# k and v projected for the two token tiles on 64 rows of the array each, with their weights loaded twice

## The chip, the cores and the metric

The kernel runs on the 8 cores of one Trainium2 chip, one batch element to a core, all with the same program and no traffic between them. The metric is the device time in microseconds of the slowest core. The engines are called as in the profile: PE is TensorE (PEld its weight loads), DVE is VectorE, ACT is ScalarE, POOL is GpSimd, and SP is the engine whose queue issues most of the transfers (ACT's queue issues the rest).

## What is computed

One transformer layer on x of 8 x 256 x 256: attention with 16 heads of width 16, whose k and v come out of a latent of 64, then layer norm, a gated feed-forward with integer weights, and layer norm again. What the change touches is the start:

```python
q = x @ Wq
c_kv = x @ Wkv_down                # 256 tokens x 64
k = c_kv @ Wk_up                   # 64 -> 256, 16 heads of 16
v = c_kv @ Wv_up                   # 64 -> 256
q[..., 4:], k[..., 4:] = rope(q[..., 4:]), rope(k[..., 4:])
weights = softmax(causal(q @ k.T / 4))
x = layernorm(x + weights @ v)
x = layernorm(x + down(silu(gate(x)) * up(x)))
```

All of it is in float32 (or an equivalent split into two parts).

## The kernel before

Each core holds 256 tokens as two token tiles of 128. Every engine has its own program, written out by hand in the order in which it runs, and semaphores tie them together; there is no scheduler. The order of TensorE at the start is: 8 warm-up matmuls, c (L545, from x and wkv_down, which is stored twice side by side, so that c stands on rows 0 to 63 and once more on rows 64 to 127), 2 warm-up matmuls, `project_q(0)`, `project_k(0)`, `project_q(1)`, `project_k(1)`, where the halves are heads 0 to 7 and 8 to 15, and then the turning (transposing) of q and k half by half with `turn_q` and `turn_k`.

`project_k` (L561) multiplies c for each token tile by k's weights on all 128 rows. The weights fill rows 0 to 63 of wkv_sb only; rows 64 to 127 are set to zero by VectorE (L356, semaphore rest_set), so the second copy of c adds nothing. v is made in the same way (L691), much later, between `turn_less(0)` and `scores(3)`.

Behind each half of q and k, VectorE's `rotate` multiplies by the cosine and sine tables (rope_sb), GpSimd's `add_swapped` (L225) adds the swapped pairs, TensorE turns the result and ScalarE copies it out of PSUM (L263 for q, L287 and L291 for k).

Then come units of two heads. `scores(u)` (L613, L616) writes the scores of a unit on 32 rows of the array for each head; VectorE takes the maxima of each unit (L386, 4 operations) and writes them beside q; `turn_less(g)` (L627) turns q with its maxima for a group of two units; ScalarE copies that to less_t (L273); `scores_t(u)` (L643, L646) makes the scores a second time, transposed and with the maximum taken off; ScalarE takes the exponential (L268), and GpSimd masks (L237). ScalarE's order around v is: the copy of less_t, the copy of v to v_aug (L296), a look at up_w (L281), the exponential of unit 0. `weigh(g)` (L661) multiplies by v. Then come the first norm, the feed-forward (L740, L751) and the second norm.

PSUM has eight banks: first4 is four of them and the two tensors back two each. q's halves use banks 0 and 2 of first4, k's halves bank 1 of first4 and the second bank of back[1], and v that bank again. So `scores(0)` in banks 0 and 1 waits for the rotation of k's first half (turned[1] at 2), and `scores(1)` in banks 2 and 3 for that of q's second half.

Transfers: SP issues x, the rope table and k's and v's weights together (64 rows of 512 columns), then waits for x, and issues gate_w, up_w, down_w (1 MB each) and the rest (L186 to L198). ScalarE's queue brings wkv_down and the two halves of wq. GpSimd converts the three big weights (L218) between its other work.

## Time and profile before

| what | us |
|---|---|
| median of three runs | 54.66 |
| lowest and highest of them | 52.99, 54.9 |
| the profiled execution | 53.4 |
| its span, slowest core (core 4) | 51.5 |
| PE, PEld busy | 43.2, 31.6 |
| DVE, ACT, POOL busy | 33.7, 29.2, 15.2 |

The span runs from the first to the last instruction of a core; the profiled execution's own time is 1.9 us more. The spans of the eight cores lie between 50.1 and 51.5 us. Busy times are sums over the whole span; what a change is worth is read from the stage in which it stands, from the chain of work that ended last and from the waits there. All rows shown below are of core 4, and times in them count from the start of its span.

### The profile page before, as it was taken

What the parts mean: (1) busy time and instruction counts of PE and PEld (TensorE: products, weight loads), DVE (VectorE), ACT (ScalarE), POOL (GpSimd) and SP (SyncE); (2) the same over time, 40 slices, a digit from 0 to 9 for tenths busy, and PEclk for the clock granted to TensorE, in tenths of its full rate; (3) what the DMA queues carried; (4) which work ended last, traced back from release to release, by engine and by line L of the source; (5) the groups of instructions that cost most, each with busy time, mean ns of one, the idle gap of its engine ahead of it and who ended that gap; (6) DMA issues with size and microseconds to landing.
All of it is one profiled execution on the core that took longest, in us unless ns stands there. A gap on an engine that the chain in (4) does not pass through costs nothing.

```text
span 51.5 us, 1092 instructions; the slowest of 8 cores (50.1 to 51.5 us)
## 1 busy us (share of the span) xinstructions
PE 43.2 (84%) x382; PEld 31.6 (61%) x382; DVE 33.7 (65%) x142; ACT 29.2 (57%) x60; POOL 15.2 (29%) x30
## 2 busy tenths in 40 slices
PE   2997999988889969898999989989999999991000
PEld 1331769855657949596555434348999999990000
DVE  1880003950996597966899989681588885559930
ACT  0180020052596997589979795973678866950400
POOL 5400000799929359956708100000000000000000
PEclk9999999999999999999999999999999999999999
DMA  0389339999999960000000000000000000000033
GB/s 0 72 248 204 108 35 248 337 369 391 297 260 322 329 185 0 0 0 0 0 13 0 0 0 0 0 0 0 0 0 6 13 0 0 0 13 0 0 102 102
DMA packets 3766, 4.71 MB, mean 91 GB/s; under 512 B 752, under 2 KB 3184, under 8 KB 3760
## 3 DMA queue, kind: packets, MB, share of 16 engines
q1 hardware_dynamic: 3200, 4.23, 27.3%
q10 hardware_dynamic: 560, 0.39, 3.0%
q8 instruction: 4, 0.07, 0.5%
q14 instruction: 2, 0.02, 0.1%
HBM read 4.36 MB, written 0.26 MB: 90 GB/s over the span
## 4 chain that ended last, share of the span: by engine, by line
PE 65%; DVE 15%; DMA 8%; ACT 4%; issue 2%
PE back L740 16%; DVE negated L386 9%; DMA wd_sb<-wkv_down 8%; PE first L751 7%; PE first L661 6%; PE first L536 6%; PE back L545 4%; PE first L553 3%; PE first L616 3%; PE first L613 3%; PE back L627 3%; PE first L669 2%; PE back L643 2%; PE back L691 2%; DVE z L516 2%
## 5 line engine op out<-in xcount | busy, mean ns | idle before, releaser
L386 DVE CUSTOM_DVE_ANT_0 negated<-first,mask_sb 128x128 f32<-128x128 f32 (+1 forms) x32 | 9.3, 353 | 3.6 <-PE first L616 3.6
L268 ACT ACTIVATE pex<-back 128x768 f32<-128x768 f32 x8 | 6.3, 807 | 1.0 <-PE back L646 1.0
L740 PE MATMUL back<-x1t_high,w_high 128*128 128x256 f32 x32 | 6.5, 285 | 0.1
L740 PE MATMUL back<-x1t_low,w_high 128*128 128x256 f32 x32 | 6.5, 286 | 0.0
L218 POOL TENSOR_SCALAR w_high<-raw 128x1024 fp32r<-128x1024 int32 x6 | 6.2, 1049 | 1.0 <-DMA raw<-up_w 1.0
L237 POOL TENSOR_SCALAR_AFFINE_SELECT pex<-pex 128x512 f32<-128x512 f32 x8 | 5.1, 638 | 4.3 <-ACT pex L268 4.0
L487 DVE SCALAR_TENSOR_TENSOR hf<-back,us_sb,sg 128x256 f32<-128x256 f32 x8 | 3.9, 484 | 3.0 <-ACT sg L336 2.2
L336 ACT ACTIVATE sg<-back,gs_sb 128x256 f32<-128x256 f32 x8 | 3.8, 475 | 3.1 <-PE back L740 3.1
L740 PEld LDWEIGHTS back<-x1t_high,w_high 128*128 128x128 f32 x32 | 5.0, 192 | 0.6 <-DVE x1t_high L460 0.6
L281 ACT ACTIVATE w_low<-raw,largest 128x512 fp32r<-128x512 uint32 (+1 forms) x6 | 5.1, 860 | 0.0
L536 PE MATMUL back<-warm 128*128 128x512 bf16 x10 | 4.3, 589 | 1.0 <-DVE warm L353 1.0
L740 PEld LDWEIGHTS back<-x1t_low,w_high 128*128 128x128 f32 x32 | 5.0, 191 | 0.1
L225 POOL TENSOR_TENSOR stack<-stack,swp 128x96 f32<-128x96 f32 x8 | 2.8, 393 | 7.2 <-DVE swp L369 7.2
L643 PE MATMUL back<-less_t,stack_t 32*128 32x256 f32 x32 | 4.9, 424 | 0.0
L616 PE MATMUL first<-stack_t 32*128 32x256 f32 x32 | 4.3, 376 | 0.0
L367 DVE TENSOR_TENSOR stack<-first,rope_sb 128x256 f32<-128x256 f32 x3 | 1.3, 421 | 4.6 <-PE first L553 4.6
L263 ACT ACTIVATE stack_t<-back 128x512 f32<-128x512 f32 x2 | 1.2, 598 | 4.9 <-PE back L573 4.9
L613 PE MATMUL first<-stack_t 32*128 32x128 f32 x32 | 3.3, 307 | 0.7 <-ACT stack_t L287 0.4
L751 PE MATMUL first<-w_high,hid_high 128*128 128x256 f32 x16 | 3.7, 283 | 0.0
L751 PE MATMUL first<-w_high,hid_low 128*128 128x256 f32 x16 | 3.7, 283 | 0.0
L478 DVE TENSOR_TENSOR hid_low<-hf,hid_high 128x256 fp32r<-128x256 f32 x8 | 3.3, 416 | 0.2 <-ACT hid_high L329 0.2
L329 ACT ACTIVATE hid_high<-hf 128x256 fp32r<-128x256 f32 x8 | 3.3, 409 | 0.3 <-DVE hf L487 0.3
(92 smaller groups left out, 86.4 us busy)
## 6 DMA issues: line engine op xcount, KB each, us to landing
raw<-gate_w SPq DMA_DIRECT2D x1, 1024.0 KB, 7.3
raw<-up_w SPq DMA_DIRECT2D x1, 1024.0 KB, 10.0
raw<-down_w SPq DMA_DIRECT2D x1, 1024.0 KB, 13.0
xt_sb<-x_t SPq DMA_DIRECT2D x1, 256.0 KB, 3.8
wq_sb<-wq ACTq DMA_DIRECT2D x2, 128.0 KB, 4.1
res<-x_tok SPq DMA_DIRECT2D x1, 256.0 KB, 13.2
out<-z SPq DMA_DIRECT2D x2, 128.0 KB, 1.7
wd_sb<-wkv_down ACTq DMA_DIRECT2D x1, 128.0 KB, 4.0
```

The costliest lines, as they stand in the source:

```text
L218: pool.tensor_scalar(high[w][:, cols], raw[:, w, cols], -ZERO_POINT, 1.0, ALU.add, ALU.mult)\
L237: pool.affine_select(out=blocks, in_=blocks, compare_op=ALU.is_ge, fill=0.0, base=0, pattern=[[0, UH * TT], [1, P]], channel_multiplier=-1 ...
L268: act.activation(pex[u][:, :, 0:TCOL], back[u % 2][:, :, 0:TCOL], ACT.Exp, scale=SCORE_SCALE).then_inc(exp_done, 1)
L281: act.activation(low[w][:, at:at + size], raw[:, w, at:at + size].bitcast(U32), ACT.Relu, bias=largest[:], accum_out=over[:, n:n + 1]).the ...
L386: dve.tensor_tensor_reduce(out=negated[:, u % 2, t, hh, 0:mask.shape[1]], in0=front[u % 2][:, hh, of], in1=mask, scale=-1.0, scalar=-MASKE ...
L487: dve.scalar_tensor_tensor(out=hf[f % 4][:], in0=ps_u[f % 2], scalar=us_sb[:, f:f + 1], in1=sg[f % 2][:], op0=ALU.mult, op1=ALU.mult).then ...
L536: pe.matmul(at, warm[:].to_broadcast([P, P]), warm[:].to_broadcast([P, 512]), start=True, stop=True)
L613: pe.matmul(ps[:, 0:P], q[:, 0:P], k[:, 0:P], start=True, stop=False, skip_group_check=True)
L616: op = pe.matmul(ps[:, P:TCOL], q[:, P:S], k, start=False, stop=True, skip_group_check=True)
L643: pe.matmul(ps[:, 0:S], k[:, 0:P], q, start=True, stop=False, skip_group_check=True)
L740: op = pe.matmul(ps[f % 2], w[wp][:, k, f * P:(f + 1) * P], x1t[xp][:, k, :], start=(m == 0), stop=(m == len(todo) - 1))
L751: op = pe.matmul(ps_y[t], hid[xp][:, f, t * P:(t + 1) * P], w_down[wp][:, f, :], start=(f == 0 and m == 0), stop=(f == KF - 1 and m == len ...
```

## The change

k and v are made for token tile 0 on rows 0 to 63 of the array and for token tile 1 on rows 64 to 127. Both copies of c are there already, so the weights have to be on both halves: k's weights are loaded twice (64 rows of 256 columns each), directly behind x and ahead of the rope table, and v's weights twice behind gate_w, with a semaphore of their own (ld_wv). VectorE's memset of the empty rows goes. The two tiles write to different PSUM banks, so the banks are dealt out anew: the two tensors back become one of four banks, last4 (back[0] and back[1] are its halves), q takes banks 0 and 1 of first4, k's halves banks 2 and 3 of first4 and of last4, and v the banks 2 and 3 of last4. The waits follow: `scores(0)` now waits for the rotation of q's second half and `scores(1)` for that of k's first; `turn_k` has its own place for the first group of each half and loses a wait; v waits for the copy of k's second half (k_moved) and for its weights.

```diff
-        back = [ctx.enter_context(nc.psum_tensor(f"back{n}", [P, UH, 512], F32)) for n in range(2)]
-        ps_q, ps_k = ([m[:, 0:2 * P].rearrange("p (t n) -> p t n", t=TT) for m in banks] for banks in
-                      ((first4[:, 0, :], first4[:, 2, :]), (first4[:, 1, :], back[1][:, 1, :])))
-        ps_v = back[1][:, 1, :].rearrange("p (t n) -> p t n", t=TT)
+        last4 = ctx.enter_context(nc.psum_tensor("last4", [P, 2 * UH, 512], F32))
+        back = [last4[:, UH * n:UH * (n + 1), :] for n in range(2)]
+        ps_q = [first4[:, n, 0:2 * P].rearrange("p (t n) -> p t n", t=TT) for n in range(2)]
+        ps_k = [m[:, 2:4, 0:P] for m in (first4, last4)]
+        ps_v = back[1][:, :, 0:E]
...
-        ps_turned_k = [back[0][:, 1, 0:S], back[1][:, 0, 0:S], back[1][:, 0, 0:S], back[1][:, 0, S:]]
+        ps_turned_k = [first4[:, 3, 0:S], back[0][:, 1, 0:S], back[1][:, 0, 0:S], back[1][:, 0, S:]]
...
             sp.dma_start(xt_sb[:], x_t.rearrange("(k p) t -> p k t", p=P)).then_inc(ld_xt, 16)
+            for t in range(TT):
+                sp.dma_start(wkv_sb[t * LAT:(t + 1) * LAT, 0:E], wkv_up[:, 0:E]).then_inc(ld_wkv, 16)
             sp.dma_start(rope_sb[:], rope_t.rearrange("(t p) n -> p t n", p=P)).then_inc(ld_rope, 16)
-            sp.dma_start(wkv_sb[0:LAT, :], wkv_up).then_inc(ld_wkv, 16)
...
+                if w == 0:
+                    for t in range(TT):
+                        sp.dma_start(wkv_sb[t * LAT:(t + 1) * LAT, E:], wkv_up[:, E:]).then_inc(ld_wv, 16)
...
-            dve.memset(wkv_sb[LAT:, :], 0.0).then_inc(rest_set, 1)
...
                 for t in range(TT):
-                    op = pe.matmul(ps_k[half][:, t, :], c_sb[:, t * P:(t + 1) * P], wkv_sb[:, half * P:(half + 1) * P],
-                                   start=True, stop=True)
+                    rows = slice(t * LAT, (t + 1) * LAT)
+                    op = pe.matmul(ps_k[half][:, t, :], c_sb[rows, t * P:(t + 1) * P],
+                                   wkv_sb[rows, half * P:(half + 1) * P], start=True, stop=True)
...
-                if half == 1:
-                    pe.wait_ge(k_moved[0], 2)
                 pe.wait_ge(k_rotated[half], TT)
...
                 if u == 0:
+                    pe.wait_ge(turned[0], 4)
+                elif u == 1:
                     pe.wait_ge(turned[1], 2)
-                elif u == 1:
-                    pe.wait_ge(turned[0], 4)
...
-            pe.wait_ge(ld_wkv, 16)
-            pe.wait_ge(rest_set, 1)
+            pe.wait_ge(ld_wkv, 16 * TT)
...
             pe.wait_ge(turned[1], 4)
+            pe.wait_ge(k_moved[1], 1)
+            pe.wait_ge(ld_wv, 16 * TT)
             for t in range(TT):
-                pe.matmul(ps_v[:, t, :], c_sb[:, t * P:(t + 1) * P], wkv_sb[:, E:], start=True, stop=True)\
+                rows = slice(t * LAT, (t + 1) * LAT)
+                pe.matmul(ps_v[:, t, :], c_sb[rows, t * P:(t + 1) * P], wkv_sb[rows, E:], start=True, stop=True)\
                   .then_inc(v_done, 1)
```

The first place is TensorE's program around v, before (`turn_less(0)` is L627, v is L691, `scores(3)` L613 and L616, `scores_t(0)` L643; an instruction is two passes in the trace):

```order
L627 MATMUL back<-ident,stack 128x128 [waits q_moved1,reduced]
L627 MATMUL back<-ident,stack 128x128
L691 MATMUL back<-wkv_sb,c_sb 128x256 [waits k_turned]
L691 MATMUL back<-wkv_sb,c_sb 128x256
L613 MATMUL first<-stack_t 128x128 [waits reduced]
L613 MATMUL first<-stack_t 128x128
L616 MATMUL first<-stack_t 128x256 x2
L643 MATMUL back<-less_t,stack_t 128x256 [waits less_ready]
```

The same place in the changed kernel, whose lines stand three to five further down (last is last4):

```order
L630 MATMUL last<-ident,stack 128x128 [waits q_moved1,reduced]
L630 MATMUL last<-ident,stack 128x128
L696 MATMUL last<-wkv_sb,c_sb 128x256 [waits ld_wv,k_moved1,k_turned]
L696 MATMUL last<-wkv_sb,c_sb 128x256
L616 MATMUL first<-stack_t 128x128 [waits reduced]
L616 MATMUL first<-stack_t 128x128
L619 MATMUL first<-stack_t 128x256 x2
L646 MATMUL last<-less_t,stack_t 128x256 [waits less_ready]
```

The order and the number of instructions are the same; v's first one has two waits more.

The second place is SP's queue of transfers, before:

```order
L186 DMA xt_sb<-x_t 128x2x256
L187 DMA rope_sb<-rope_t 128x2x28
L188 DMA wkv_sb<-wkv_up 64x512
L191 DMA raw<-gate_w 128x2x1024
L191 DMA raw<-up_w 128x2x1024
L191 DMA raw<-down_w 128x8x256
```

And in the changed kernel:

```order
L187 DMA xt_sb<-x_t 128x2x256
L189 DMA wkv_sb<-wkv_up 64x256 x2
L190 DMA rope_sb<-rope_t 128x2x28
L193 DMA raw<-gate_w 128x2x1024
L197 DMA wkv_sb<-wkv_up 64x256 x2
L193 DMA raw<-up_w 128x2x1024
L193 DMA raw<-down_w 128x8x256
```

The rope table went one place back, behind two loads of k's weights, and two loads of v's weights stand between gate_w and up_w.

## Rows read from the trace of the kernel before

**Rows 1.** The chain that ended last: start us, us, what; core 4.
```profile
0.80 4.03 DMA wd_sb<-wkv_down
...
4.96 2.04 PE back L545 x4
...
8.36 0.45 PE first L561 x4
...
15.17 0.44 PE back L627 x2
15.61 0.87 PE back L691 x4
```

**Rows 2.** TensorE's timeline around v: start us, us, engine, line, xcount.
```profile
15.17 0.44 PE L627 MATMUL back<-ident,stack 128*128 128x128 f32 x2 [0.19 <-DVE stack L386]
...
15.34 0.27 PE L627 MATMUL back<-ident,stack 128*128 128x128 f32 x1
...
15.45 1.03 PE L691 MATMUL back<-wkv_sb,c_sb 128*128 128x256 f32 x4
16.41 0.38 PE L613 MATMUL first<-stack_t 32*128 32x128 f32 x2
```

**Rows 3.** VectorE's and ScalarE's timelines around v.
```profile
16.15 0.08 DVE L386 DVE_READ_ACCUMULATOR2_ANT stack<- 128x1 f32 x1
17.38 0.29 DVE L386 CUSTOM_DVE_ANT_0 negated<-first,mask_sb 128x128 f32<-128x128 f32 x1 [1.14 <-PE first L616]
...
15.65 0.38 ACT L273 ACTIVATE less_t<-back 128x256 f32<-128x256 f32 x1
16.51 0.60 ACT L296 ACTIVATE v_aug<-back 128x512 f32<-128x512 f32 x1 [0.48 <-PE back L691]
17.01 0.71 ACT L281 ACTIVATE w_low<-raw,largest 128x512 fp32r<-128x512 uint32 x1
```

**Rows 4.** TensorE's timeline at the scores of units 2 and 5.
```profile
14.39 0.38 PE L616 MATMUL first<-stack_t 32*128 32x256 f32 x2
...
14.61 0.38 PE L616 MATMUL first<-stack_t 32*128 32x256 f32 x2
...
18.80 0.27 PE L627 MATMUL back<-ident,stack 128*128 128x128 f32 x1
...
19.00 0.38 PE L613 MATMUL first<-stack_t 32*128 32x128 f32 x2
```

**Rows 5.** GpSimd's adds for q's first half, and TensorE's weight loads behind them.
```profile
9.28 0.74 POOL L225 TENSOR_TENSOR stack<-stack,swp 128x96 f32<-128x96 f32 x2 [7.25 <-DVE swp L369]
...
10.13 0.42 PEld L573 LDWEIGHTS back<-ident,stack 128*128 128x128 f32 x4 [0.17 <-issue]
10.76 0.20 PEld L585 LDWEIGHTS back<-ident,stack 128*128 128x128 f32 x2 [0.21 <-POOL stack L225]
```

**Rows 6.** SP's queue of transfers: start us, us to issue.
```profile
0.81 0.43 SPq L186 DMA_DIRECT2D xt_sb<-x_t  x1
...
1.81 0.53 SPq L188 DMA_DIRECT2D wkv_sb<-wkv_up  x1
4.67 0.37 SPq L191 DMA_DIRECT2D raw<-gate_w  x1
```

**Rows 7.** Transfers: KB each, median us from issue to landing.
```profile
raw<-gate_w SPq DMA_DIRECT2D x1, 1024.0 KB, 7.3
...
xt_sb<-x_t SPq DMA_DIRECT2D x1, 256.0 KB, 3.8
...
wkv_sb<-wkv_up SPq DMA_DIRECT2D x1, 128.0 KB, 4.7
```

**Rows 8.** GpSimd's timeline behind up_w, and one stretch's DMA share and GB/s (last two).
```profile
15.17 2.06 POOL L218 TENSOR_SCALAR w_high<-raw 128x1024 fp32r<-128x1024 int32 x2 [1.05 <-DMA raw<-up_w]
18.58 0.64 POOL L237 TENSOR_SCALAR_AFFINE_SELECT pex<-pex 128x512 f32<-128x512 f32 x1 [1.36 <-ACT pex L268]
...
12.00:15.20 3.20, 2.78 (x33) 1.81 (x32) 2.39 (x17) 1.71 (x3) 2.15 (x4) 1.00 1.11 317
```

More of the change, by code:

```diff
@@ L150, in build @@
             sem("zeroed"), sem("consts"), sem("warm_set"), sem("ones_set"), sem("largest_set"))
-        rest_set = sem("rest_set")
+        ld_wv = sem("ld_wv")
         eps_set = sem("eps_set")
@@ L295, in _ @@
             act.wait_ge(v_done, TT)
-            act.activation(v_aug[:, :, :, 0:HD], heads_of(ps_v), ACT.Copy).then_inc(v_ready, 1)
+            act.activation(v_aug[:, :, :, 0:HD], ps_v.rearrange("p t (h d) -> p t h d", h=HEADS), ACT.Copy).then_inc(v_ready, 1)
             look(2, 3)
```

## The prediction

> **What bounds the kernel now.** I read the chain of work that ended last first, because every engine is partly idle and only a chain tells which idle time costs something. It starts with a transfer (wd, the down-projection weights of k and v, 4.03 us), then c takes TensorE for 2.04 us, k's first half 0.45 us and, much later, v 0.87 us [rows 1]. In this stretch TensorE is the chain almost alone: v's four passes stand between the turning of the first group of queries (turn_less, L627) and the scores of unit 3 (L613). Second I read TensorE's timeline around v, to see where a pass begins, since the chain shows only ends: the last pass of the turning begins at 15.34, the four passes of v fill 15.45 to 16.48, and the first pass of the scores begins at 16.41 [rows 2]. Third, the timelines of the engines that wait for these scores: VectorE is through with unit 2 at 16.15 + 0.08 = 16.23 and then idles 1.14 us until 17.38, released by those scores, and ScalarE is through with less_t at 15.65 + 0.38 = 16.03 and idles 0.48 us until v is there at 16.51 [rows 3]. So v sits on the path with two engines behind it that are ready. Last I read GpSimd and the weight loads around the first half of k, and then the transfers, because the change moves loads on SP's queue.
>
> **v on half the rows: what goes and what comes.** Today v is two matmuls, each of two passes over 256 columns, all 128 rows. Four passes take 1.03 us, of which the last pass itself is 0.38 (the length of a pass of 256 columns [rows 4]), so the fourth begins at 15.45 + 1.03 - 0.38 = 16.10 and they follow at (16.10 - 15.45) / 3 = 0.22 us. From that fourth pass to the scores it is 16.41 - 16.10 = 0.31 us: 0.22 of columns and 0.09 of something else. That something else shows in another place too. From the last 128-row pass of the next turning (18.80) to the first 32-row pass of scores (19.00) it is 0.20 us, while from the same kind of pass (15.34) to v's first, which is also on 128 rows, it is 0.11 [rows 2, 4]. Both passes have 128 columns, so a step between row heights costs some 0.09 us.
>
> Whether two 64-row tiles run together is not in this trace, but two 32-row tiles do: in the scores of unit 2 both heads' first passes of 256 columns begin at 14.39 and both second ones at 14.61; the whole pair of matmuls is two steps of 0.22 us where four would be needed in a row [rows 4]. I carry that over: v's two tiles (token tile 0 on rows 0 to 63, tile 1 on rows 64 to 127, each into a bank of its own) begin together. Then, on the times of rows 2 and 4: first passes at 15.34 + 0.20 = 15.54, second passes at 15.54 + 0.22 = 15.76, scores at 15.76 + 0.31 = 16.07. Before it was 16.41: a gain of 0.34 us.
>
> Bounds: if neither side of v paid the step, the first passes would begin at 15.45 and the scores at 15.45 + 0.22 + 0.22 = 15.89, a gain of 0.52; with the step behind v alone it is 0.43. If the tiles did not overlap at all, the scores would come at 15.54 + 3 x 0.22 + 0.31 = 16.51, a loss of 0.10. I take 0.34, as both parts of it have a row of the nearest kind.
>
> The Trainium skill has a rule that speaks against the change: in "TensorEngine Tiling (Array Packing)", Key Properties, changing the tiling mode (not just the tile) drains TensorE. By that rule alone v would pay two drains where before it paid one, which is the 0.34; without it the sum would use 0.43. The trace agrees with the rule: 0.20 us with a change of row height against 0.11 without.
>
> **Does the gain get through?** VectorE would be released at 17.38 - 0.34 = 17.04, 0.8 us after it is free; ScalarE's copy of v would start at 16.17, after its less_t (16.03) [rows 3]. less_t is what would be late next: scores_t(0) stands right behind the scores of unit 3 and needs it, so beyond about 0.35 us of gain that instruction would begin to wait and hide part of the rest. The added waits in front of v (k_moved of the second half, and v's weights) have the scores of unit 3 queued behind them, hence all of VectorE; what they wait for is early, below. Behind v the chain consists of TensorE, VectorE and ScalarE work, so I carry all of the 0.34 to the end.
>
> **k on half the rows: nothing.** Each half of k is 0.45 us now, four passes at 0.11 [rows 1]. In pairs it is two steps of between 0.11 and 0.22 us, and two steps of row height at 0.09: 0.40 to 0.62 us, so from a gain of 0.05 to a loss of 0.17 a half. On either side it is covered. The turning of q's first half starts its weight load at 10.13, and what it needs from GpSimd is done at 9.28 + 0.74 = 10.02, so at most 0.1 us can be won there; the turning of k's first half then waits 0.21 us for GpSimd and starts at 10.76 [rows 5]. GpSimd runs through from 9.28, set off by q's first half, which ends ahead of k. If k took 0.17 us longer in both halves, the four passes of the q turning (0.42 us from 10.13) would end at about 10.13 + 0.34 + 0.42 = 10.89 and the cover would be gone by 0.1. I take 0, with 0.1 either way.
>
> **The loads.** In front, rope's table and k's and v's weights (one load on 64 rows) become two loads of k's weights, then rope. The bytes of the two loads are those of the one. xt lands at 0.81 + 3.8 = 4.6 and wd at 0.80 + 4.03 = 4.83 [rows 1, 6, 7]. So about 0.2 us of wd lie behind the end of xt, and in that time its partner on the engines is k's weights now, and not the small rope table. If that partner halves wd's speed, c starts 0.2 us later; if it is just as before, nothing changes. c starts the chain, so this counts in full: 0 to +0.2; I take +0.1, the middle, since no row shows the two kinds of partner apart.
>
> k's second load is issued at about 1.24 + 2 x 0.53 = 2.3 and rope behind it; with the landing time of today's k and v load (4.7) even rope is there at 7.0, k and q's rotation need them from 8.36 on [rows 1, 6, 7]. v's weights stand behind gate_w, which lands at 4.67 + 7.3 = 12.0; 128 KB at the 317 GB/s of that stretch are 0.4 us, so they are there at 12.4, and v begins at 15.54 [rows 6 to 8]. up_w moves by the same 0.4: GpSimd, which waited for it until 15.17, would start at 15.6 and be through at 17.6, ahead of its mask at 18.58 - 0.34 [rows 8]; ScalarE reads up_w first at 17.01 - 0.34 = 16.67 [rows 3]. down_w moves as much, and is first converted behind that mask. All at 0; the price if v's weights were late is one for one. The VectorE memset that goes ended long before VectorE had work: 0.
>
> **Sum.** -0.34 (v) + 0 (k) + 0.1 (front) = -0.24 us. The profiled execution took 53.4 us, 1.9 around a span of 51.5, so 53.2 us by itself. That execution lies between the lowest and the median of the three runs shown (52.99 and 54.66). On the median the same change makes 54.66 - 0.24 = 54.4 us, my forecast. From the bounds, -0.52 - 0.1 to +0.10 + 0.1 + 0.2, it is 54.0 to 55.1 for this median. As runs of one program lie between 52.99 and 54.9, a median after can also fall among the lower ones: 52.99 - 0.5 = 52.5. The range I give is 52.5 to 55.0.
>
> **Rivals.** (1) No steps of row height are paid between 64 rows and its neighbours: gain 0.43 to 0.52, and nothing in front: 54.2 us. For it: the 0.09 is seen only between 128 and 32 rows. Against it: it is seen on both sides, into 32 rows and from v's last pass to 32 rows. (2) The change does not do what it says: the 64-row tiles run one after another. v costs 0.10 more and the front 0.1, so 54.9 us. Against it: the 32-row pairs that begin together [rows 4]; for it: no row with 64. (3) Slower than before: the front decides. k's two loads are on the engines ahead of the rest of wd. If all their 128 KB went ahead of wd's end, at the 317 GB/s of rows 8 c would start 0.41 us late; from 0.34 on that is more than v gives back, and with 0.41 the time is 54.7 us, with k's 0.1 as well 54.8. Against it: wd is issued half a microsecond before the first k load, and lands only 0.2 behind xt.
>
> The Trainium skill says in "DMA: Bandwidth & Descriptors", Queues, rings and completion order, that each DMA engine takes turns between the queues it has work for, packet by packet. By that wd, on ScalarE's queue, would share and not stand behind k's loads, which speaks against (3); no row here shows single packets.
>
> **Chances.** Forecast 0.62, (1) 0.15, (2) 0.08, (3) 0.15. A measurement of this kernel can tell about 2%, 1.1 us, from no change. No case gets there by itself; what is left is that the runs scatter by more: faster 0.05, same 0.90, slower 0.05.
>
> **What would show it.** Right: v's passes begin in pairs about 0.22 us apart, about 0.2 us behind the last turning pass; VectorE's idle time before unit 3 shrinks from 1.14 to about 0.8; the turning of k still waits for GpSimd. Wrong: v's passes begin one at a time; v or k waits for its load; c starts later by 0.3 or more; scores_t(0) waits for less_t; or VectorE has no idle time left before unit 3.

## The result and the profile after

The changed kernel is slower: 55.92 us median of 4 runs (57.01, 56.81, 54.79, 55.03), against 53.83 for 4 runs of the kernel before taken with them (54.66, 52.99, 54.90, 52.94). The ratio is 1.037, 95% interval [1.027, 1.047]; it compares the faster group of each kernel's runs, 54.79 and 55.03 against 52.99 and 52.94, though the slowest cores of the first two stand at 53.1 and 53.3 us, which is called a late rise below. The profiled execution took 57.01 us, and its slowest core is core 3.

The first view to read is that of the cores: span and mean granted clock of TensorE. The five others stand between 50.8 and 51.2 us.

```profile
core 2: 51.0 us, clock 1.000
core 3: 55.3 us, clock 0.904
...
core 5: 52.5 us, clock 0.974
```

All cores have the same work, so this is not yet an explanation but a direction: one core has lost 4 us and a tenth of its clock, another 1.5 us, and the rest none. What the change does to the code is seen on a core such as core 0 or 2; what it does to the time of the slowest core has to be looked for on cores 3 and 5.

**An undisturbed core.** TensorE's timeline around v on core 0; the lines answer to [rows 2].

```profile
14.66 0.44 PE L630 MATMUL last<-ident,stack 128*128 128x128 f32 x2 [0.19 <-DVE stack L390]
15.03 0.70 PE L696 MATMUL last<-wkv_sb,c_sb 64*128 64x256 f32 x4
15.66 0.38 PE L616 MATMUL first<-stack_t 32*128 32x128 f32 x2
```

Of the row of four passes narrow stretches show the first two and the last two alone:

```profile
15.03 0.49 PE L696 MATMUL last<-wkv_sb,c_sb 64*128 64x256 f32 x2
...
15.35 0.38 PE L696 MATMUL last<-wkv_sb,c_sb 64*128 64x256 f32 x2
```

From v's first pass to the scores it is 15.66 - 15.03 = 0.63 us, before it was 0.96 [rows 2]. Ahead of v the step that was forecast is paid: the last pass of the turning begins at 14.83, v at 15.03, 0.20 us where it was 0.11. v's two tiles begin together, as the 32-row pairs do [rows 4]: each of the first two passes lasts 0.48 us and both together 0.49, each of the last two lasts 0.38 and both together 0.38. What is new is that the first pair is 0.10 longer than the second, so that the second begins 0.32 us behind it, where 256 columns took 0.22. The same was there before, in the first pairs of the scores of unit 2, of 128 columns (core 4):

```profile
14.06 0.38 PE L613 MATMUL first<-stack_t 32*128 32x128 f32 x2 [0.24 <-DVE stack L386]
...
14.28 0.28 PE L613 MATMUL first<-stack_t 32*128 32x128 f32 x2
```

The first pair takes 0.22 us to the second, the second 0.11 to the next pair, which begins at 14.39 [rows 4]. The first passes behind a change of row height are longer, besides beginning later.

For k, two timelines side by side, of TensorE and ScalarE: before (core 4), then after (core 0).

```profile
7.31 1.05 PE L553 MATMUL first<-wq_sb,xt_sb 128*128 128x128 f32 x8
...
8.65 1.06 PE L553 MATMUL first<-wq_sb,xt_sb 128*128 128x128 f32 x8
...
10.16 0.63 PE L573 MATMUL back<-ident,stack 128*128 128x128 f32 x4
...
10.77 0.66 PE L585 MATMUL back<-ident,stack 128*128 128x128 f32 x4
10.83 0.60 ACT L263 ACTIVATE stack_t<-back 128x512 f32<-128x512 f32 x1 [3.40 <-PE back L573]
...
11.85 0.52 PE L613 MATMUL first<-stack_t 32*128 32x128 f32 x8 [0.42 <-ACT stack_t L287]
```

```profile
6.71 1.05 PE L557 MATMUL first<-wq_sb,xt_sb 128*128 128x128 f32 x8
...
8.12 1.16 PE L557 MATMUL first<-wq_sb,xt_sb 128*128 128x128 f32 x8
...
9.63 0.66 PE L578 MATMUL last<-ident,stack 128*128 128x128 f32 x4
...
10.16 0.44 PE L588 MATMUL first<-ident,stack 128*128 128x128 f32 x2
...
10.32 0.60 ACT L268 ACTIVATE stack_t<-last 128x512 f32<-128x512 f32 x1 [3.46 <-PE last L578]
...
11.34 0.52 PE L616 MATMUL first<-stack_t 32*128 32x128 f32 x8 [0.52 <-ACT stack_t L292]
```

Times from q's first pass, before and after: q's second half begins 1.34 and 1.41 us later and takes 1.06 and 1.16, as it now stands behind k's 64-row passes; q's turning (L573, now L578) begins 2.85 and 2.92 later, ScalarE's copy of it (L263, now L268) 3.52 and 3.61, and the scores, which wait for the copies behind that one, 4.54 and 4.63. The chain that ended last runs this way in both. The turning of k (L585, now L588) is not on it: it begins 3.46 and 3.45 us after q's first pass. So k costs 0.09 us.

The stages of three cores, each from the start of a first pass on TensorE's timeline to that of the next (the last one to the end of the span):

| stage, us | before, core 4 | after, core 2 | after, core 3 |
|---|---|---|---|
| q to k | 0.89 | 0.98 | 0.98 |
| k to the turning of q | 1.96 | 1.93 | 1.93 |
| to scores(0) | 1.69 | 1.71 | 1.71 |
| to v | 3.60 | 3.70 | 3.69 |
| v to scores(3) | 0.96 | 0.63 | 0.63 |
| to turn_less(1) | 2.25 | 2.28 | 3.28 |
| to weigh | 5.96 | 5.96 | 7.41 |
| to the transposition behind the first norm | 8.69 | 8.69 | 10.79 |
| to the end | 18.23 | 18.25 | 18.26 |
| sum from q | 44.23 | 44.13 | 48.68 |

On core 2 the change as a piece of code is worth -0.10 us. On core 3 the same code takes 4.55 us more, in three stages that hold no changed instruction.

**Core 3: a late load, a wait, and then the clock.** SP's queue there (start, us to issue), answering to [rows 6]:

```profile
4.87 0.37 SPq L193 DMA_DIRECT2D raw<-gate_w  x1
5.29 1.10 SPq L197 DMA_DIRECT2D wkv_sb<-wkv_up  x2
6.43 1.05 SPq L193 DMA_DIRECT2D raw<-up_w  x1
```

Before, on core 4, up_w was issued behind gate_w at once:

```profile
5.09 0.50 SPq L191 DMA_DIRECT2D raw<-up_w  x1
```

And two transfers of core 3 with their time from issue to landing, answering to [rows 7]:

```profile
raw<-up_w SPq DMA_DIRECT2D x1, 1024.0 KB, 10.7
...
wd_sb<-wkv_down ACTq DMA_DIRECT2D x1, 128.0 KB, 4.3
```

v's two loads took SP 1.10 us to issue, and up_w, queued behind them, 1.05 us itself. So up_w is issued at 6.43 and lands near 6.43 + 10.7 = 17.1; before, on core 4, GpSimd had it at 15.17 [rows 8]. Of each two neighbouring cores one gets x later than the other, 3.8 to 4.1 us after its issue and not 3.1 to 3.3, and up_w too: on the four later cores of each profile it landed at 14.8 to 15.7 before and lands at 16.4 to 17.1 now. What comes of it stands in the timeline of all engines on core 3:

```profile
15.70 0.60 ACT L301 ACTIVATE v_aug<-last 128x512 f32<-128x512 f32 x1 [0.28 <-PE last L696]
...
16.53 0.29 DVE L390 CUSTOM_DVE_ANT_0 negated<-first,mask_sb 128x128 f32<-128x128 f32 x1 [0.91 <-PE first L619]
...
17.18 0.72 ACT L286 ACTIVATE w_low<-raw,largest 128x512 fp32r<-128x512 uint32 x1 [0.88 <-DMA raw<-up_w]
17.23 2.05 POOL L223 TENSOR_SCALAR w_high<-raw 128x1024 fp32r<-128x1024 int32 x2 [2.82 <-DMA raw<-up_w]
...
17.90 0.79 ACT L273 ACTIVATE pex<-last 128x768 f32<-128x768 f32 x1
...
18.83 0.41 PE L630 MATMUL last<-ident,stack 128*128 128x128 f32 x2 [1.47 <-DVE stack L390]
```

ScalarE is through with v_aug at 15.70 + 0.60 = 16.30, then stands still for 0.88 us at its look at up_w, and the exponential of unit 0, queued behind the look, begins at 17.90. TensorE needs that exponential, and its second turning (turn_less(1)) comes after 1.47 us of idle time, where on core 2 it is 0.48. The row names VectorE as the releaser, but the turning begins 0.14 us behind the end of the exponential (17.90 + 0.79 = 18.69), as it did before (17.71 + 0.80 = 18.51, and 18.66); e9 below has the same wait with ScalarE named. So whatever holds ScalarE ahead of this exponential holds TensorE. GpSimd waits 2.82 us for the same load [rows 8: 1.05].

Then come the stretches of the same core, with the granted clock in the third column from the right:

```profile
18.00:20.80 2.80, 1.97 (x26) 1.76 (x30) 1.49 (x11) 2.48 (x6) 2.34 (x4) 1.00 0.89 284
...
22.00:31.00 9.00, 8.79 (x78) 5.50 (x78) 4.84 (x23) 5.45 (x9) 4.17 (x7) 0.50 0.01 2
31.10:33.00 1.90, 1.90 (x36) 0.94 (x34) 1.59 (x7) 1.17 (x4) 0.47 (x1) 1.00 0.00 0
```

After the idle time TensorE still runs at full speed until 20.8, then 10 us at a granted clock of 0.50, that is 1.2 GHz and not 2.4. The wait itself is 1.00 us of the loss (3.28 against 2.28); the clock is 1.45 + 2.10 = 3.55. The Trainium skill describes the pattern in "TensorE: Matmul & The Clock Gate", HAM oscillation — how this bites in real kernels: a wait for a transfer throttles TensorE, and the next piece of work starts slow. The trace agrees on this core that a fall follows the wait; but the work behind the wait does not start slow here, it runs at full speed from 18.83 to 20.8.

**Core 5: the start.** TensorE's timeline of the first matmuls on core 5, and two lines of core 3:

```profile
5.28 2.05 PE L549 MATMUL last<-xt_sb,wd_sb 128*128 128x256 f32 x4 [0.69 <-DMA wd_sb<-wkv_down]
...
7.97 1.47 PE L557 MATMUL first<-wq_sb,xt_sb 128*128 128x128 f32 x8
9.37 0.49 PE L566 MATMUL first<-wkv_sb,c_sb 64*128 64x128 f32 x4
```

```profile
5.23 1.10 PE L549 MATMUL last<-xt_sb,wd_sb 128*128 128x256 f32 x4 [1.00 <-DMA wd_sb<-wkv_down]
...
6.61 1.05 PE L557 MATMUL first<-wq_sb,xt_sb 128*128 128x128 f32 x8
```

c takes 2.05 us on core 5 and 1.10 on core 3, the eight passes of q 1.47 and 1.05. These are the same instructions, so on core 5 TensorE still runs at its lower speed there. (The trace's first entry of a granted clock stands at 8.82 us on core 5, at 3.74 on core 3 and at 6.95 on core 4 of before; ahead of it the column of granted clocks is no guide.) On core 5 TensorE was idle for 0.69 us ahead of c, waiting for wd; on core 4 before it was 0.37, and c began at 4.96 [rows 1]. k begins at 9.37, 1.17 later than on core 4 before, and the span is 52.5 us, 1.0 more than that core's. I call this a late rise, and what core 3 shows a fall. Idle time ahead of c is not enough for it, as core 3 shows. In the kept profiles of all runs four cores have their first entry at 8.8 to 9.6 us (core 5 here, core 5 of e2, core 2 of e3 and core 7 of e10 below): each was idle for 0.55 to 0.69 us ahead of c, and c took 2.04 or 2.05. Where c took as long behind at most 0.41 us of idle time, the first entry stands at 7.0 us at the latest; and every other core with more than 0.51 us of idle time, up to 1.24, had c in 1.10.

### The profile page after: what moved, and what is told of

The parts are those of the page before. It is cut to its first block, busy times and chain, and to the rows that moved or that the text cites. A ratio compares the mean times of both kernels' runs of the same rounds, so it can differ in the third digit from the quotient of the medians.

```text
span 55.3 us, 1094 instructions; the slowest of 8 cores (50.8 to 55.3 us)
## 1 busy us (share of the span) xinstructions
PE 45.4 (82%) x382; PEld 32.3 (59%) x382; DVE 33.3 (60%) x141; ACT 29.3 (53%) x60; POOL 15.1 (27%) x30
## 4 chain that ended last, share of the span: by engine, by line
PE 68%; DVE 13%; DMA 8%; ACT 4%; issue 2%
PE last L745 15%; DVE negated L390 8%; PE first L664 8%; DMA wd_sb<-wkv_down 8%; PE first L756 7%; PE first L540 6%; PE last L646 5%; PE first L619 4%; PE last L630 4%; PE first L616 4%; PE first L557 4%; PE first L672 2%; PE last L649 2%; PE last L549 2%; DVE z L520 1%
## 5 line engine op out<-in xcount | busy, mean ns | idle before, releaser
L273 ACT ACTIVATE pex<-last 128x768 f32<-128x768 f32 x8 | 6.3, 806 | 3.3 <-PE last L649 3.3
L745 PE MATMUL last<-x1t_high,w_high 128*128 128x256 f32 x32 | 6.5, 285 | 0.1
L745 PE MATMUL last<-x1t_low,w_high 128*128 128x256 f32 x32 | 6.5, 286 | 0.0
L646 PE MATMUL last<-less_t,stack_t 32*128 32x256 f32 x32 | 6.3, 577 | 0.0
L491 DVE SCALAR_TENSOR_TENSOR hf<-last,us_sb,sg 128x256 f32<-128x256 f32 x8 | 3.9, 483 | 2.9 <-ACT sg L341 2.2
L341 ACT ACTIVATE sg<-last,gs_sb 128x256 f32<-128x256 f32 x8 | 3.8, 475 | 3.1 <-PE last L745 3.1
L745 PEld LDWEIGHTS last<-x1t_high,w_high 128*128 128x128 f32 x32 | 5.0, 191 | 0.6 <-DVE x1t_high L464 0.6
L745 PEld LDWEIGHTS last<-x1t_low,w_high 128*128 128x128 f32 x32 | 5.0, 191 | 0.2 <-DVE x1t_low L468 0.2
L664 PE MATMUL first<-pex,v_aug 128*17 128x256 f32 (+1 forms) x64 | 4.7, 425 | 0.0
L649 PEld LDWEIGHTS last<-less_t,stack_t 32*128 32x128 f32 x32 | 4.1, 276 | 0.4
L616 PE MATMUL first<-stack_t 32*128 32x128 f32 x32 | 3.6, 329 | 0.7 <-ACT stack_t L292 0.5
L268 ACT ACTIVATE stack_t<-last 128x512 f32<-128x512 f32 x2 | 1.2, 597 | 5.0 <-PE last L578 5.0
## 6 DMA issues: line engine op xcount, KB each, us to landing
raw<-up_w SPq DMA_DIRECT2D x1, 1024.0 KB, 10.7
```

The costliest lines, as they stand in the source:

```text
L273: act.activation(pex[u][:, :, 0:TCOL], back[u % 2][:, :, 0:TCOL], ACT.Exp, scale=SCORE_SCALE).then_inc(exp_done, 1)
L616: pe.matmul(ps[:, 0:P], q[:, 0:P], k[:, 0:P], start=True, stop=False, skip_group_check=True)
L646: pe.matmul(ps[:, 0:S], k[:, 0:P], q, start=True, stop=False, skip_group_check=True)
L649: op = pe.matmul(ps[:, S:TCOL], k[:, P:S], q[:, P:S], start=False, stop=True, skip_group_check=True)
L664: op = pe.matmul(ps_o[g][hh * VP:hh * VP + VW, t * P:S], v_aug[:, t, g * GH + hh, :], w[:, 0:S] if t == 0 else w[:, S:TCOL], start=(t == 0 ...
L745: op = pe.matmul(ps[f % 2], w[wp][:, k, f * P:(f + 1) * P], x1t[xp][:, k, :], start=(m == 0), stop=(m == len(todo) - 1))
```

## The experiments

Three theories were to be told apart. **UPW**: falls come from up_w, which the two loads of v's weights push past ScalarE's look. **ROWS**: falls come from the 64-row matmuls (their shorter v, their steps of row height). **The start**: late rises come from TensorE waiting longer for wd, because the two loads of k's weights run beside it. In all of them k's and v's values stay what they are; where a load goes to a tile that nobody reads, it is there for its traffic alone. Counted in each run: a fall (a core with a mean clock of 0.93 or less and a span of 53.5 us or more) and, without one, a late rise (the slowest core at 52.5 us or more). Outside the profiled executions only spans and mean clocks are known.

**e1, the loads alone.** The kernel before with the change's loads; the second copies go to a spare tile.

```diff
-            sp.dma_start(wkv_sb[0:LAT, :], wkv_up).then_inc(ld_wkv, 16)
+            for t in range(TT):
+                sp.dma_start((wkv_sb[0:LAT, 0:E], spare[LAT:, 0:E])[t], wkv_up[:, 0:E]).then_inc(ld_wkv, 16)
...
+                if w == 0:
+                    for t in range(TT):
+                        sp.dma_start((wkv_sb[0:LAT, E:], spare[LAT:, E:])[t], wkv_up[:, E:]).then_inc(ld_wv, 16)
```

> The change's loads (k's weights twice ahead of rope, v's twice behind gate_w, the second copies into a spare tile that nobody reads) with the matmuls and PSUM banks of before. Theory LOADS (the added and moved transfers make wd, wq and up_w late, TensorE idles, its clock rises later or falls): slower than before by 2 to 5%, about as the change (ratio 1.037); up_w lands at 16 us or later on some cores and ScalarE's look at it waits there. Theory ROWS (the 64-row matmuls leave TensorE too little work and the clock falls for that): ratio 1.00, at most 1.005, and no core with a fall of the clock that before does not have.

Measured: 53.32, 55.04, 53.01, 54.84; ratio 1.002 [0.993, 1.011]. On core 0 of the profiled run ScalarE waited for up_w until 17.03 and TensorE was idle for 1.29 us, but no core's clock fell. Two of four runs show a late rise. Four runs settle neither question.

**e2, the matmuls alone.** The change with SP's queue as before; the second copy of both weights is one load on ScalarE's queue behind wq.

```diff
+            act.dma_start(wkv_sb[LAT:, :], wkv_up).then_inc(ld_wkv, 16)
```

> The change's matmuls and PSUM banks, but SP's queue as before (rope, then k's and v's weights in one load on rows 0 to 63, nothing behind gate_w); the second copy for rows 64 to 127 is one load on ScalarE's queue behind wq. Theory LOADS: wd, gate_w and up_w land as before, so what is left is the 0.34 us of v: ratio 0.99 to 1.00. Theory ROWS: the matmuls are those of the change, so 1.03 to 1.04 again.

Measured: 54.35, 54.92, 53.16, 54.71, no fall, three late rises. It is no clean undoing, because a new wait came in: k stands waiting for its second copy, on core 6 for 1.68 us.

```profile
8.20 0.49 PE L562 MATMUL first<-wkv_sb,c_sb 64*128 64x128 f32 x4 [1.68 <-DMA wkv_sb<-wkv_up]
```

**e3, the front alone** (v's loads on ScalarE's queue, the rest as the change).

```diff
-                if w == 0:
-                    for t in range(TT):
-                        sp.dma_start(wkv_sb[t * LAT:(t + 1) * LAT, E:], wkv_up[:, E:]).then_inc(ld_wv, 16)
...
+            for t in range(TT):
+                act.dma_start(wkv_sb[t * LAT:(t + 1) * LAT, E:], wkv_up[:, E:]).then_inc(ld_wv, 16)
```

> The change with v's two loads taken away from behind gate_w and put on ScalarE's queue behind wq; the front of SP's queue (x, k's weights twice, rope) stays. Splits theory LOADS: if the front does it (wd and wq late, the clock's rise late), ratio 1.03 and some core's clock rises behind 8 us; if the place behind gate_w does it (up_w late), ratio 0.99 to 1.00. Theory ROWS: 1.03 to 1.04.

Measured: 54.53, 54.18, 55.04, 54.69; ratio 1.027 [1.018, 1.035]. No fall; ScalarE waits for up_w on no core. A late rise in three runs and a slowest core just under the bound in the fourth. Core 2 of the profiled run shows it as core 5 did after, with 0.55 us of idle time ahead of c:

```profile
5.14 2.05 PE L548 MATMUL last<-xt_sb,wd_sb 128*128 128x256 f32 x4 [0.55 <-DMA wd_sb<-wkv_down]
```

**e4, v's loads behind gate_w alone** (front as before, k's second copy on ScalarE's queue).

```diff
-            for t in range(TT):
-                sp.dma_start(wkv_sb[t * LAT:(t + 1) * LAT, 0:E], wkv_up[:, 0:E]).then_inc(ld_wkv, 16)
             sp.dma_start(rope_sb[:], rope_t.rearrange("(t p) n -> p t n", p=P)).then_inc(ld_rope, 16)
+            sp.dma_start(wkv_sb[0:LAT, 0:E], wkv_up[:, 0:E]).then_inc(ld_wkv, 16)
...
+            act.dma_start(wkv_sb[LAT:, 0:E], wkv_up[:, 0:E]).then_inc(ld_wkv, 16)
```

> The change with the front as before in order and bytes on SP's queue up to half of one load (x, rope, k's weights for rows 0 to 63), k's second copy on ScalarE's queue behind wq, and v's two loads behind gate_w as in the change. If the place behind gate_w does it: up_w lands at 16 us or later on the cores that get their data second, ScalarE's look at it waits up to 1 us, a core's clock falls behind 17 us, and the ratio is 1.02 to 1.04. If the front does it: 0.99 to 1.00. Theory ROWS: 1.03 to 1.04.

Measured: 52.95, 53.43, 57.09, 53.58; ratio 1.005 [0.996, 1.014]. No late rise, one fall. With four runs each, the two troubles seem to separate by their loads: e3, with k's loads in front, has late rises and no fall, e4, with v's loads ahead of up_w, the reverse.

**e5 to e8, two cures.** e5 is the change with nine warm-up matmuls ahead of c and not eight, which shortens the idle time there; e6 the change with ScalarE's look at up_w behind the exponential of unit 0; e7 both; e8 the kernel before with nine warm-ups.

```diff
-WARM_START, WARM_LOAD, WARM_NORM, WARM_TURN = 8, 2, 12, 2
+WARM_START, WARM_LOAD, WARM_NORM, WARM_TURN = 9, 2, 12, 2
...
-            look(2, 3)
             exponential(0)
+            look(2, 3)
```

> The change with one more warm-up matmul ahead of c (9 instead of 8), which takes TensorE to about 5.0 us instead of 4.6 and so covers most of the time in which it stands idle until wd is there. Theory GAP (the change's loads bring wd later on the core that is served second, TensorE idles 0.55 us or more before c, and the clock's rise comes at 8.8 to 9.6 us instead of by 7): the cores of 52.5 to 53.3 us go, and what is left is runs near 53.0 to 53.5, with a run of 56.8 to 57 now and then where the clock falls later. Rival LUCK (the four runs of the change only met more often what before meets in 4 of 11 runs): half of the runs or so at 54.2 to 55.0, as without the matmul. Rival ROWS (64-row matmuls): 1.03.

> The change with ScalarE's first look at up_w put behind the exponential of unit 0 instead of ahead of it. Theory UPW (v's loads behind gate_w make up_w late, ScalarE waits for it with the exponential of unit 0 queued behind, TensorE idles 1.0 to 1.5 us, and the granted clock of that core falls to half from about 21 us on): no run at 56 us or above and no core with a mean clock of 0.91, against 2 of the change's 4 runs; the idle time before the turning of the second group goes back to 0.5 us or below on all cores. The runs with cores of 52.5 to 53.3 us stay: median 54.2 to 55.0. Rival ROWS: falls stay, as v is still on 64 rows.

> The change with both: 9 warm-up matmuls and the look at up_w behind the exponential of unit 0. GAP and UPW together: all runs at 52.6 to 53.4 us, below or at the fast runs of before, no late rise and no fall. ROWS: 1.02 to 1.04 still.

> The kernel before with 9 warm-up matmuls instead of 8. If the idle time before c is what makes some runs of before 54.7 to 54.9 us (4 of 11), they go and all runs are at 52.8 to 53.4. If those runs have another cause, 1 or 2 of 6 stay there. Says what part of e7's gain is the warm-up alone.

Measured: e5 53.65 median, ratio 1.008 [1.005, 1.010], one late rise and one fall in 6 runs; e6 54.99, 1.008 [1.004, 1.012], six late rises and two falls in 12; e7 53.50, 1.006 [1.004, 1.009], neither in 6 (53.29 to 53.58); e8 53.32, 1.002 [0.998, 1.005], one late rise in 9. The ninth warm-up takes most late rises away and costs nothing that can be seen. Moving the look failed as a cure: e6 has two falls, and the order is worse in itself (from turn_less(1) to weigh 6.44 us in e7, 5.96 otherwise). In the profiled executions of e6 and e7 ScalarE waits for up_w on no core, though it lands as late as 17.4 us, and TensorE is idle for 0.42 us ahead of turn_less(1). If that held in the two runs with falls, which no profile holds, UPW does not explain them.

**e9, the change itself again,** for more runs and another profile with a fall.

> The change itself once more, for more runs of it. If the slow rise of the clock on a core (spans of 52.5 to 53.5 us) is what made its first four runs slow, some runs now escape it and lie at 53.0 to 53.6 us, the others at 54.5 to 55.2, and falls of the clock (a span of 55 us) come in fewer than half. If the 64-row matmuls themselves cost 3%, no run is below 54.3.

Measured: 57.21, 53.40, 54.37, 54.58, 54.69, 56.99. The profiled run has a fall on core 6, whose timeline and stretches are:

```profile
17.34 0.72 ACT L286 ACTIVATE w_low<-raw,largest 128x512 fp32r<-128x512 uint32 x1 [1.37 <-DMA raw<-up_w]
...
18.99 0.41 PE L630 MATMUL last<-ident,stack 128*128 128x128 f32 x2 [1.96 <-ACT pex L273]
```

```profile
19.10:20.90 1.80, 1.80 (x26) 1.56 (x30) 0.59 (x5) 1.48 (x5) 1.46 (x3) 1.00 0.55 150
21.00:31.00 10.00, 9.79 (x91) 6.27 (x84) 5.52 (x29) 5.97 (x10) 5.12 (x8) 0.50 0.01 3
```

Core 5 of the same execution waited too, and its clock stayed:

```profile
17.12 0.72 ACT L286 ACTIVATE w_low<-raw,largest 128x512 fp32r<-128x512 uint32 x1 [0.92 <-DMA raw<-up_w]
...
18.78 0.41 PE L630 MATMUL last<-ident,stack 128*128 128x128 f32 x2 [1.51 <-DVE stack L390]
```

```profile
21.00:31.00 10.00, 9.44 (x130) 5.88 (x123) 8.47 (x39) 8.49 (x15) 5.80 (x9) 1.00 0.01 2
```

So the length of the wait alone does not decide: 1.96 us of idle time with a fall, 1.51 without, and 1.47 with one on core 3 after.

**e10 and e11, v alone on 64 rows.** k, the rope table and SP's queue as before; v's second copy is one load of 64 KB on ScalarE's queue, behind wq. e11 has nine warm-ups as well.

```diff
+            act.dma_start(wkv_sb[LAT:, E:], wkv_up[:, E:]).then_inc(ld_wv, 16)
...
-            dve.memset(wkv_sb[LAT:, :], 0.0).then_inc(rest_set, 1)
+            dve.memset(wkv_sb[LAT:, 0:E], 0.0).then_inc(rest_set, 1)
...
-                pe.matmul(ps_v[:, t, :], c_sb[:, t * P:(t + 1) * P], wkv_sb[:, E:], start=True, stop=True)\
+                pe.matmul(ps_v[:, t, :], c_sb[rows, t * P:(t + 1) * P], wkv_sb[rows, E:], start=True, stop=True)\
```

> Only v on 64 rows; k, the rope table and SP's queue as before; the second copy of v's weights is one load of 64 KB on ScalarE's queue behind wq, and k's empty rows are set to zero as before. From the stages of the change: the way from the first scores to those of unit 3 is 0.24 us shorter and k's 0.09 is not paid, so a core without a late load takes 44.0 us from q's first pass to its end, against 44.24 before. The runs without a late rise: 0.2 us below those of before (ratio 0.995 to 1.00); late rises as often as before (about 4 in 10), no fall. ROWS: falls or 1.02 to 1.04.

> The same with 9 warm-up matmuls: late rises go (at most 1 run of 6), all others at 52.8 to 53.3 us, 0.1 to 0.4 us below the kernel before with 9 warm-up matmuls (53.26).

Measured: e10 53.04 median of 13, ratio 0.996 [0.994, 0.998], four late rises, no fall; on core 2 the stages from q to the end sum to 44.02, 0.21 under core 4 of before. e11 53.18 of 12, ratio 0.999 [0.996, 1.003], no late rise and one fall (58.08) that no profile holds. So v's half is a gain of the size of its steps (-0.33 in the block, +0.10 ahead of it, +0.04 behind), and e10 is the one version that beats the kernel before, by 0.4%.

**e12, a late up_w without any 64-row matmul.** The kernel before with nine warm-ups and eight loads of 64 KB between gate_w and up_w, seven of them to tiles that nobody reads.

```diff
+                    for t in range(TT):
+                        sp.dma_start((wkv_sb[0:LAT, E:], spare[LAT:, E:])[t], wkv_up[:, E:]).then_inc(ld_wv, 16)
+                    for n in range(6):
+                        sp.dma_start(more[LAT:, n, :], wkv_up[:, E:]).then_inc(ld_more, 16)
```

> All matmuls as before (128 rows), 9 warm-up matmuls, front as before with k's weights alone, and eight loads of 64 KB behind gate_w instead of the change's two (six of them into a tile that nobody reads), so that up_w is later still by 1.5 to 2.5 us. Theory UPW: ScalarE's look at up_w waits 1 to 3 us on most cores, TensorE idles as long before the turning of the second group, and the granted clock falls to half on some core in most runs: 55 to 58 us. ROWS: the wait costs its own length, 54 to 56 us, and no core has a fall, as nothing is on 64 rows.

Measured: 58.94 to 62.67, a fall in all 8 runs, on several cores each. Core 4 of the profiled run, timeline and stretches:

```profile
19.25 0.72 ACT L286 ACTIVATE w_low<-raw,largest 128x512 fp32r<-128x512 uint32 x1 [2.84 <-DMA raw<-up_w]
...
20.91 0.66 PE L632 MATMUL back<-ident,stack 128*128 128x128 f32 x2 [3.42 <-ACT pex L273]
```

```profile
19.50:33.00 13.50, 11.88 (x102) 8.49 (x106) 6.17 (x32) 8.08 (x15) 7.54 (x10) 0.50 0.28 85
33.10:35.00 1.90, 1.90 (x36) 0.88 (x24) 1.23 (x4) 1.90 (x5) 1.27 (x2) 1.00 0.00 0
```

The chain is the same as on core 3 after, longer in each link: up_w at 19.25, 3.42 us of idle time, and a granted clock of 0.50 for more than 13 us, which here begins within the idle time. Five cores of this execution fall, behind 2.31 to 3.42 us of idle time. Cores 0 and 3 did not wait (0.48 us idle) and did not fall; core 6 was idle for 2.14 us and did not fall either. A late up_w suffices for falls, and no 64-row matmul is needed.

**e13 to e15, the change's own lateness.** All with nine warm-ups, so that the start is out of the way as far as it can be: e13 is e3 (64-row matmuls, up_w directly behind gate_w), e14 is e5 once more (64-row, up_w late), e15 is e1 (128-row, up_w late).

> The change with nine warm-ups and v's two loads on ScalarE's queue, so that up_w stands directly behind gate_w as before. Theory (late up_w makes the falls of the clock): no core at or above 55 us with a mean clock near 0.90 in any run, and with nine warm-ups no core at 52.5 or above; every run 53.2 to 53.7, ratio 1.002 to 1.006 (what the 0.1 us of k costs and the warm-up, less what v gives). Rival (the 64-row matmuls themselves, or chance): a fall in about one run of eight, as in the runs with nine warm-ups and late up_w.

> The change with nine warm-ups once more (as the fifth kernel), for more runs. Both theories: undisturbed runs at 53.4 to 53.7, ratio 1.005 to 1.010. Theory: a fall in 1 to 3 runs of some 10, and if the profiled run has one, ScalarE on that core waits for up_w and TensorE is idle 1.3 us or more behind it ahead of the turning of unit 2. Rival: falls also on cores where ScalarE did not wait.

> The kernel before with nine warm-ups and the change's loads (second copies into a tile that nobody reads), all matmuls on 128 rows. Theory: up_w is as late as in the change, so falls come here too, in 1 to 3 runs of some 10. Rival (64-row matmuls): none, and the time 53.2 to 53.6, ratio 1.000 to 1.006 in the undisturbed runs.

Measured, 12 runs each: e13 53.34 median, ratio 1.002 [0.999, 1.005], no fall, three late rises (54.81, 55.35, 54.99), so the part on the start missed; e14 53.63, 1.001 [0.997, 1.006], one fall and two late rises; e15 53.72, 1.004 [1.001, 1.007], four falls and one late rise. SP's queue in e13 shows what was taken out (core 1: up_w issued 0.42 us behind gate_w, 1.56 on core 3 after):

```profile
5.09 0.37 SPq L193 DMA_DIRECT2D raw<-gate_w  x1
5.51 0.47 SPq L193 DMA_DIRECT2D raw<-up_w  x1
```

In e15, core 1 shows the wait on 128-row matmuls; the profiled run has no fall:

```profile
17.55 0.72 ACT L285 ACTIVATE w_low<-raw,largest 128x512 fp32r<-128x512 uint32 x1 [0.96 <-DMA raw<-up_w]
...
19.21 0.41 PE L631 MATMUL back<-ident,stack 128*128 128x128 f32 x2 [1.54 <-DVE stack L390]
```

The count over all kernels:

| kernels | runs | falls |
|---|---|---|
| up_w behind v's loads, 64-row matmuls (change, e4 to e7, e9, e14) | 50 | 9 |
| up_w behind those loads, 128-row matmuls (e1, e15) | 16 | 4 |
| eight loads, 128-row matmuls (e12) | 8 | 8 |
| up_w directly behind gate_w, 64-row matmuls (e2, e3, e10, e11, e13) | 45 | 1 |
| up_w directly behind gate_w, 128-row matmuls (before in these jobs, e8) | 89 | 2 |

Falls go with the place of up_w, not with the row height: 13 of 66 against 3 of 134, e12 left out. ROWS fell. (e14's one fall in 12 would be thin by itself; e15's four against none in e13 are the clearer pair.) The three show that falls also come without the cause found here (one of them, 70.72 us, has all eight cores at a low clock), and so may the two of e6: the runs with the look moved (e6, e7) are 18 of the first row's 50 and have 2 of its 9 falls. The kept profiles speak for the wait: of their 136 cores seven fall, each behind 1.47 us or more of idle time ahead of turn_less(1); six others were idle for 1.42 to 2.14 us there and did not fall, and none of the rest for more than 1.29. Late rises: in the change's front with eight warm-ups (change, e3, e6, e9) 14 of the 20 runs without a fall, with e1 16 of 24; in the same front with nine (e5, e7, e13, e14) 6 of 34 without a fall, with e15 7 of 42; in the kernel before 21 of 78.

## Why the prediction was wrong

It forecast 54.4 us, between 52.5 and 55.0, and "same" with 0.90. It was 55.92 us and slower. Step by step:

- **The step that failed: the loads behind gate_w, "All at 0".** The sum let up_w move by the 0.4 us that 128 KB take at 317 GB/s. It was issued 1.3 us later (6.43 on core 3, 5.09 on core 4 before), 1.10 of it for issuing v's loads, then took 1.05 us to issue and not 0.50, and landed near 17.1, past ScalarE at 16.30 and not ahead of it. I had set ScalarE's look at 16.67 against 15.6; the margin of 1.1 us was smaller than the error. Bytes over a rate was the wrong price for two short loads in a queue: the time to issue was in the trace of before (0.53 us for such a load [rows 6]), and was used for k's loads but not for v's.
- **The term that was missing: the clock.** Each wait entered the sum at its own length. TensorE's idle time can also set its speed: on core 3 the wait cost 1.00 us and the fall behind it 3.55. The sum had no such term, and the range no such tail. Nor did the text ask what parts 52.99 from 54.66 and 54.9 in the runs of before, and took it for scatter. In the later jobs the runs of before lie at 52.8 to 53.5 without a late rise or a fall and at 54.3 to 55.2 with a late rise, so the 54.66 on which the forecast stood most likely had one; its cores are not on record.
- **The front, +0.1 (0 to 0.2).** The direction was right, the size was not: c began 5.28 on core 5, at most 4.99 on a core of before, hence up to 0.3 later, with wd landing 4.3 us after its issue and not 4.0 to 4.1. In the kept profiles wd lands on the last of the eight cores 4.1 us after its issue where no load is added at the start (before, e8, e12), and 4.2 to 4.6 in the ten with the change's front; with an added load on ScalarE's queue (e2, e4, e10, e11) it is 4.2 or 4.3. Rival (3) had this wait for up to 0.41 us, but at the wait's own price of 54.7 to 54.8. What a late rise adds is seen on core 5: k 1.17 us later and a span of 52.5. That late rises come far more often with this front is shown by the counts; that the idle time ahead of c delays the rise where the clock is not up yet is argued from the four such cores of the profiles, and core 3, which waited 1.00 us, had its clock up already (3.74).
- **v, -0.34.** The pairs came and begin together, and both steps of row height came. The term that was mis-sized is the first pair: behind the change of row height its passes take 0.48 us and not 0.38, the second pair begins 0.32 behind it and not 0.22, and v's first pass to the scores is 0.63 and not 0.53. The scores of unit 2 showed this before. With 0.09 ahead that is -0.24, and -0.20 with the 0.04 behind. The Trainium skill's rule in "TensorEngine Tiling (Array Packing)", Key Properties, that a change of tiling mode drains TensorE, is borne out by the 0.20 against 0.11 ahead of v. VectorE's idle time ahead of unit 3 went from 1.14 to 0.91 us on core 3 (forecast about 0.8), and scores_t(0) did not wait for less_t, which was there at 15.03 + 0.38 = 15.41 on that core, ahead of 15.58.
- **k, 0.** It is +0.09, at the end of the bound of 0.1 that the text gave. The cover named there, GpSimd ahead of the turning of k, is beside the path: the scores wait for ScalarE's copies, the first of which is of q, and q's second half begins 0.07 later and takes 0.10 longer. The sign named for it failed as well, as the turning of k no longer waits for GpSimd (0.21 before [rows 5]).
- **The memset, 0.** Nothing in any trace speaks against it.

v and k together give -0.10 us on an undisturbed core. Where the 2.1 us between the medians come from: late rises in 5 and falls in 4 of the 10 runs of the change (with e9); its one run with neither took 53.40, against 53.22 for the median of before in that job. With v's loads out of up_w's way and nine warm-ups (e13) the changed matmuls cost 0.2% or nothing.

Open: why one core falls and another with as long a wait does not, what made the single falls without a late up_w (one in e11, one core and one whole chip in before) and the two of e6, as no profile of them exists, and why the first passes behind a change of row height are longer.

## What to carry to other kernels

A small load put into a queue ahead of a large one costs its time to issue and moves all that is queued behind, so price it by the issue times in the trace, and compare the new landing with the first reader on every engine, the engine with work queued behind a mere look first. Where a wait leaves TensorE idle, ask what it does to the granted clock on the slowest of all cores: a wait of 1 us cost 4.5 here. And when only one core of eight is slow, read an undisturbed core for what the code does, and the slow one for what it set off.

## What the runs showed of the hardware that was not expected

- The first passes behind a change of row height took 0.10 us longer than the next: 0.48 and 0.38 in v on 64 rows, 0.38 and 0.28 in scores of 128 columns on 32 rows (before, core 4), and q's eight passes on 128 rows 1.16 us behind k on 64 rows, 1.06 behind k on 128. Two 64-row tiles begin together, as two 32-row tiles do [rows 4].
- With idle times of 1.47, 1.96 and 3.42 us in the middle of dense work the granted clock went to 0.50 for some 10 us and more. With 1.51 us (e9, core 5), 1.54 us (e15, core 1) and 2.14 us (e12, core 6) it stayed at 1.00.
- Two loads of 64 rows of 1 KB took 1.10 us of SP's time behind gate_w on core 3. The issue of the 1 MB load behind them took 0.57 to 1.10 us on the eight cores, where before it was 0.47 to 0.63 on seven and 1.28 on one.
